# Two of eight attention weight tiles turned by VectorE and 16 transfers instead of TensorE

## The edit

Tiles 4 and 5 of each image are no longer transposed by TensorE. VectorE transposes each in 32x32 blocks within its groups of 32 partitions (`turn_blocks`, one instruction of 128x1024), into BLOCKS; 16 transfers of 64 KB from the sync queue, each of 32 partitions to 32 others, carry the blocks to their partitions in ETL (`blocks_home`); ScalarE then copies both tiles at once to ETH (`pair_hi`, 128x2048) and VectorE subtracts in place (`pair_lo`, 128x2048), both at t = 0 of the next image. ETL is laid out as [slice of 32 queries][j][32], so the product reads it with a stride. E has three slots for tiles in turn and two for BLOCKS, in place of four.

```diff
--- before.py
+++ after.py
@@ -220,7 +220,7 @@
         QH, QL = sb("QH", [P, N], F32R), sb("QL", [P, N], F32R)
         KH, KL = sb("KH", [P, N], F32R), sb("KL", [P, N], F32R)
         VH, VL = sb("VH", [P, TILES, P], F32R), sb("VL", [P, TILES, P], F32R)
-        E = sb("E", [P, 4 * N])
+        E = sb("E", [P, 5 * N])
         ETH = sb("ETH", [P, 2 * TILES * HALF], F32R)
         ETL = sb("ETL", [P, 2 * TILES * HALF], F32R)
         XTH, XTL = sb("XTH", [P, TILES, P], F32R), sb("XTL", [P, TILES, P], F32R)
@@ -262,6 +262,31 @@
         K3 = sb("K3", [K_ROWS, 2 * B], F32R)
         PS = ctx.enter_context(nc.psum_tensor("PS", [P, 8 * HALF], F32))
 
+
+
+        def e_tile(t):
+            n = (0, 1, 2, 0, 1, 2, 0, 1)[t]
+            return E[:, n * N:(n + 1) * N]
+
+        BLOCKS = E[:, 3 * N:5 * N]
+        BY_BLOCKS, BY_TENSOR = (4, 5), (0, 1, 2, 3, 6, 7)
+        TURNS = len(BY_TENSOR)
+
+        def turn(b, t):
+            return TURNS * b + BY_TENSOR.index(t)
+
+        def etl_rows(h):
+
+            return ETL[:, h * TILES * HALF:(h + 1) * TILES * HALF]\
+                .rearrange("p (s j n) -> p s j n", s=16, j=TILES)
+
+        PAIR = slice(TILES * HALF, TILES * HALF + 2 * N)
+        pair_raw = ETL[:, PAIR].bitcast(F32).rearrange("p (s j n) -> p s j n", s=8, j=TILES)
+
+        def pair_eth():
+            return ETH[:, TILES * HALF:2 * TILES * HALF].rearrange("p (j m) -> p j m", j=TILES)\
+                [:, :, 0:2 * P].rearrange("p j (s n) -> p s j n", n=32)
+
         eye = MISC[:, M_EYE:M_EYE + P]
         avg = MISC[:, M_AVG:M_AVG + P]
         QI, KI, VI = 0, 1, 2
@@ -296,7 +321,7 @@
 
         def late(name, shape, column):
             return nc.alloc_sbuf_tensor_at(name, shape, F32, offset=base + 4 * column)
-        A_XTF, A_HNH, A_HNL, A_QH, A_E, A_ETL = 0, N, 2 * N, 3 * N, 9 * N, 21 * N
+        A_XTF, A_HNH, A_HNL, A_QH, A_E, A_ETL = 0, N, 2 * N, 3 * N, 9 * N, 22 * N
         SYF = late("SYF", [P, F_END], A_XTF)
         GF = late("GF", [P, 2 * 4 * CH], A_HNH)
         V3 = late("V3", [P, P], A_HNH + 2 * 4 * CH)
@@ -321,6 +346,7 @@
             v_m2 a_mag p_c25 v_c25 p_hid v_hid p_par v_ml v_n2 g_nr a_lam v_ex a_ex p_sum v_k
             p_k3 a_k3 v_k3 g_g3z p_g v_g a_g3
             p_gx a_gx p_rt a_rt p_r3 a_r3 p_v3 a_v3 v_gf p_vt a_vth v_vtl
+            v_tb d_et a_hp v_lp
             a_kbh p_kh a_kh2 g_kx p_z v_o""".split()
         s = {n: sem(n) for n in names}
         d_kxx = [sem(f"d_kxx{n}") for n in range(B)]
@@ -375,10 +401,25 @@
             sp.dma_start(XTF[:], xt[0]).then_inc(s["d_xt"], 16)
             for b in range(1, B):
                 sp.dma_start(X[:, b * N:(b + 1) * N], x_v[b]).then_inc(s["d_xs"], 16)
+
+            def blocks_home():
+
+                for a in range(4):
+                    for g in range(4):
+                        to = ETL[32 * g:32 * g + 32, PAIR].bitcast(F32)\
+                            .rearrange("p (i s n) -> p i s n", i=2, s=4)[:, :, a]
+                        of = BLOCKS[32 * a:32 * a + 32, :]\
+                            .rearrange("p (i g n) -> p i g n", i=2, g=4)[:, :, g]
+                        sp.dma_start(to, of).then_inc(s["d_et"], 16)
+
+            sp.wait_ge(s["v_tb"], 2)
+            blocks_home()
             with sp.Fori(1, B) as b:
                 sp.wait_ge(s["g_hl"], 2 * b)
                 sp.dma_start(XTF[:], xt[bass.ds(b, 1), :, :].rearrange("a p n -> (a p) n"))\
                     .then_inc(s["d_xt"], 16)
+                sp.wait_ge(s["v_tb"], 2 * b + 2)
+                blocks_home()
             sp.wait_ge(s["g_vl"], 2 * B)
             sp.dma_start(SYF[:], synf).then_inc(s["d_synf"], 16)
 
@@ -474,28 +515,33 @@
                 for k in range(2):
                     if is_later(b) or t > 0:
 
-                        pe.wait_ge(s["v_lo"], 2 * (TILES * b + t) + k - 1)
+                        pe.wait_ge(s["v_lo"], 2 * turn(b, t) + k - 1)
                     for j in range(4):
-                        c0 = (t % 4) * N + (4 * k + j) * P
+                        c0 = (4 * k + j) * P
                         ins = pe.transpose(bank(ET_BANK + k)[:, j * P:(j + 1) * P],
-                                           E[:, c0:c0 + P], eye)
+                                           e_tile(t)[:, c0:c0 + P], eye)
                     ins.then_inc(s["p_tr"], 1)
 
             def values(b, h, c, pv=PV_BANK):
 
                 if c == 0:
-                    pe.wait_ge(s["v_lo"], 16 * b + 8 * h + 8)
+                    pe.wait_ge(s["v_lo"], 2 * TURNS * b + (8, 2 * TURNS)[h])
+                    if h == 1:
+                        pe.wait_ge(s["v_lp"], b + 1)
                     if pv == PV_BANK and (is_later(b) or h > 0):
                         pe.wait_ge(s["v_ol"], 2 * b + h)
                 if h == 0 and c == 0:
                     pe.wait_ge(s["g_vl"], 2 * b + 1)
                 if h == 0 and c == 2:
                     pe.wait_ge(s["g_vl"], 2 * b + 2)
+                o = bank(pv).rearrange("p (s n) -> p s n", n=32)
                 for j in (2 * c, 2 * c + 1):
                     e0 = (h * TILES + j) * HALF
-                    for n, (a, r) in enumerate(passes(VH[:, j, :], VL[:, j, :],
-                                                      ETH[:, e0:e0 + HALF], ETL[:, e0:e0 + HALF])):
-                        ins = mm(bank(pv), a, r, j == 0 and n == 0, j == TILES - 1 and n == 2)
+                    for n, (a, r) in enumerate(passes(
+                            VH[:, j, :], VL[:, j, :],
+                            ETH[:, e0:e0 + HALF].rearrange("p (s n) -> p s n", n=32),
+                            etl_rows(h)[:, :, j])):
+                        ins = mm(o, a, r, j == 0 and n == 0, j == TILES - 1 and n == 2)
                 if c == 3:
                     ins.then_inc(s["p_pv"], 1)
                 if h == 1 and c == 1:
@@ -546,7 +592,7 @@
                 pe.wait_ge(s["v_xl"], 2 * p + 2)
                 pe.wait_ge(s["d_ana"], 32)
                 features(0, bank(MISC_BANK))
-                pe.wait_ge(s["v_lo"], 2 * (TILES * b + 6) + 1)
+                pe.wait_ge(s["v_lo"], 2 * turn(b, 6) + 1)
                 features(1, bank(ET_BANK))
 
             def mixed_x(n, h):
@@ -660,7 +706,7 @@
                         if t >= 2:
                             pe.wait_ge(s["a_exp"], TILES * b + t - 1)
                         scores(b, t)
-                        if t >= 2:
+                        if t - 2 in BY_TENSOR:
                             transposes(b, t - 2)
                     if prev:
                         if t == 1:
@@ -874,7 +920,11 @@
 
             def exp(b, t):
                 act.wait_ge(s["v_mx"], TILES * b + t + 1)
-                act.activation(E[:, (t % 4) * N:(t % 4 + 1) * N], s_bank(t), ACT.Exp,
+                if t == 2 and is_later(b):
+                    act.wait_ge(s["v_tb"], 2 * b)
+                if t == 7:
+                    act.wait_ge(s["v_tb"], 2 * b + 1)
+                act.activation(e_tile(t), s_bank(t), ACT.Exp,
                                bias=NMX[:, t % 2:t % 2 + 1],
                                accum_out=RS[:, t % 4:t % 4 + 1]).then_inc(s["a_exp"], 1)
 
@@ -882,10 +932,14 @@
                 h, i = t // 4, t % 4
                 et = ETH[:, :].rearrange("p (h j n) -> p h j n", h=2, j=TILES)
                 for k in range(2):
-                    act.wait_ge(s["p_tr"], 2 * (TILES * b + t) + k + 1)
+                    act.wait_ge(s["p_tr"], 2 * turn(b, t) + k + 1)
                     act.activation(et[:, h, 4 * k:4 * k + 4, i * P:(i + 1) * P],
                                    bank(ET_BANK + k).rearrange("p (j n) -> p j n", j=4),
                                    ACT.Copy).then_inc(s["a_hi"], 1)
+
+            def pair_hi(p):
+                act.wait_ge(s["d_et"], 256 * p + 256)
+                act.activation(pair_eth(), pair_raw, ACT.Copy).then_inc(s["a_hp"], 1)
 
             def misc_hi(dst, done, n, out_sem):
                 act.wait_ge(s[done], n)
@@ -961,8 +1015,10 @@
                 for t in range(TILES):
                     if prev and t == 4:
                         misc_hi(XTH[:, 0:4, :], "p_xt", 2 * p + 1, "a_xh")
-                    if cur and t >= 2:
+                    if cur and t - 2 in BY_TENSOR:
                         et_hi(b, t - 2)
+                    if prev and t == 0:
+                        pair_hi(p)
                     if prev and t == 1:
                         et_hi(p, 7)
                         out_hi(p, 0)
@@ -1168,13 +1224,30 @@
 
             def et_lo(b, t):
                 h, i = t // 4, t % 4
-                etl, eth = (e[:, :].rearrange("p (h j n) -> p h j n", h=2, j=TILES)
-                            for e in (ETL, ETH))
+                eth = ETH[:, :].rearrange("p (h j n) -> p h j n", h=2, j=TILES)
                 for k in range(2):
-                    dve.wait_ge(s["a_hi"], 2 * (TILES * b + t) + k + 1)
```

(35 more changed lines are left out.)

## What the kernel has to compute

```python
q, k, v = (conv1x1(group_norm(x), w, b) for w, b in ((wq, bq), (wk, bk), (wv, bv)))  # b c n
att = jnp.einsum('bci,bcj->bij', q, k) * c ** (-0.5)
att = jax.nn.softmax(att, axis=2)                       # 1024 x 1024 for each image
out = jnp.einsum('bcj,bij->bci', v, att)
x = x + conv1x1(out, wp, bp)
# ... then the second layer: fft2, a 7x7 filter per image, a channel mix, ifft2, + x
```

## Where the time went without the edit

| | before |
|---|---|
| median of 3 runs | 403.53 us (403.33 to 403.85) |
| profiled execution, span | 402.1 us |
| TensorE matmul busy | 384.7 us, 96% |
| VectorE busy | 287.2 us, 71% |
| ScalarE busy | 242.4 us, 60% |
| GpSimd busy | 207.7 us, 52% |
| chain that ended last, shares | PE 75%, DVE 9%, ACT 8%, issue 5% |
| transfers | 22.76 MB, mean 57 GB/s |

### Its profile

How to read it: one execution, slowest core, us unless ns; L and a number is a source line. 1 busy time by engine, 2 the same in 40 slices (tenths; PEclk the granted TensorE clock), 3 DMA queues, 4 the chain that set the end, 5 groups by cost and what they waited for, 6 DMA issues and landing times.

```text
span 402.1 us, 6805 instructions
## 1 busy us (share of the span) xinstructions
PE 384.7 (96%) x2237; PEld 316.9 (79%) x2237; DVE 287.2 (71%) x555; ACT 242.4 (60%) x446; POOL 207.7 (52%) x151
## 2 busy tenths in 40 slices
PE   4969999999999999999999999999999999989996
PEld 2547688888888888888888888888888766679996
DVE  3769788869895989598868968885977434206564
ACT  1468667747774777566765756774776247464440
POOL 0076737825781587267636744682575131057560
PEclk9999999999999999999999999999999999999999
DMA  4910230010001001000100010001001335026786
GB/s 112 360 57 2 92 145 0 2 52 0 0 10 42 0 0 52 0 0 0 52 0 0 0 52 0 0 0 54 2 0 27 104 91 115 2 52 158 198 220 210
DMA packets 7647, 22.76 MB, mean 57 GB/s; under 512 B 1808, under 2 KB 2576, under 8 KB 7408
## 3 DMA queue, kind: packets, MB, share of 16 engines
q0 software_dynamic: 1952, 9.13, 9.7%
q1 hardware_dynamic: 4384, 12.77, 8.9%
q10 hardware_dynamic: 1296, 0.66, 0.6%
HBM read 14.17 MB, written 4.19 MB: 46 GB/s over the span
## 4 chain that ended last, share of the span: by engine, by line
PE 75%; DVE 9%; ACT 8%; issue 5%; DMA 1%; POOL 1%; DVEq 0%; ACTq 0%
PE PS L400 58%; PE PS L480 9%; PE PS L538 5%; ACT E L877 3%; PE PS L525 2%; DVE ETL L1176 2%; DVE NMX L1161 1%; ACT ETH L886 1%; DVE XTF L1125 1%; DVE HNL L1188 1%; DMA MISC<-in_misc 1%; ACT HNH L860 1%; DVE T L1198 1%; DVE GS L1094 0%; ACT E L908 0%
## 5 line engine op out<-in xcount | busy, mean ns | idle before, releaser
L1476 POOL TENSOR_TENSOR E<-E,RI 128x1024 f32<-128x1024 f32 x64 | 124.7, 1948 | 104.6 <-DVE RI L1166 104.6
L877 ACT ACTIVATE E<-PS,NMX 128x1024 f32<-128x1024 f32 x64 | 71.5, 1118 | 43.4 <-DVE NMX L1161 43.3
L886 ACT ACTIVATE ETH<-PS 128x512 fp32r<-128x512 f32 x128 | 69.6, 597 | 35.3 <-PE PS L480 34.9
L1161 DVE TENSOR_REDUCE NMX<-PS 128x1 f32<-128x1024 f32 x64 | 77.9, 1217 | 14.6 <-PE PS L400 14.5
L1176 DVE TENSOR_TENSOR ETL<-PS,ETH 128x512 fp32r<-128x512 f32 x128 | 82.0, 682 | 4.6 <-ACT ETH L886 3.8
L480 PE MATMUL PS<-MISC,E 128*128 128x128 f32 x512 | 67.4, 274 | 3.7 <-POOL E L1476 2.7
L480 PEld LDWEIGHTS PS<-MISC,E 128*128 128x128 f32 x512 | 58.7, 140 | 15.0 <-POOL E L1476 5.9
L400 PE MATMUL PS<-ETH,VH 128*128 128x512 f32 x128 | 54.2, 423 | 0.2 <-DVE ETL L1176 0.2
L400 PE MATMUL PS<-ETH,VL 128*128 128x512 f32 x128 | 50.3, 393 | 0.0
L400 PE MATMUL PS<-ETL,VH 128*128 128x512 f32 x128 | 50.0, 391 | 0.0
L400 PE MATMUL PS<-KH,QH 128*128 128x512 f32 x128 | 41.5, 405 | 1.7 <-ACT E L877 1.2
(11 more groups left out here) (187 smaller groups left out, 705.8 us busy)
## 6 DMA issues: line engine op xcount, KB each, us to landing
XTF<-in_xt SPq DMA_DIRECT2D x8, 512.0 KB, 3.3
GX<-X POOLq DMA_DIRECT2D x8, 512.0 KB, 4.6
X<-in_x SPq DMA_DIRECT2D x7, 512.0 KB, 8.0
out<-X SPq DMA_DIRECT2D x7, 512.0 KB, 4.7
ETH<-in_synh POOLq DMA_DIRECT2D x1, 1024.0 KB, 5.1
ETH<-in_gam POOLq DMA_DIRECT2D x1, 900.4 KB, 9.2
ANH<-in_anah POOLq DMA_DIRECT2D x1, 896.0 KB, 5.1
ANL<-in_anal POOLq DMA_DIRECT2D x1, 896.0 KB, 6.8
```

What stands on the lines that cost most here:

```text
L877: act.activation(E[:, (t % 4) * N:(t % 4 + 1) * N], s_bank(t), ACT.Exp, bias=NMX[:, t % 2:t % 2 + 1], accum_out=RS[:, t % 4:t % 4 + 1]).th ...
L886: act.activation(et[:, h, 4 * k:4 * k + 4, i * P:(i + 1) * P], bank(ET_BANK + k).rearrange("p (j n) -> p j n", j=4), ACT.Copy).then_inc(s[ ...
L1161: dve.tensor_reduce(NMX[:, t % 2:t % 2 + 1], s_bank(t), AX.X, ALU.max, negate=True)\
L1476: TT(e, e, RI[:, t % 4:t % 4 + 1].broadcast_to([P, N]), ALU.mult)\
```

## A guess before measuring

TensorE and VectorE were taken as level, the chain through VectorE binding. From 403.5 us, +7.7 for seven images, 1.5 given back by the first and about 1 for the last made 410.7; 409 was taken, range 396 to 421.

## Measured

Change in run time: +6.5%.

| | before | after |
|---|---|---|
| median of the runs that were timed together | 403.69 us (403.33 to 404.07, 4 runs) | 429.97 us (429.49 to 430.97, 4 runs) |
| ratio after / before | | 1.0653, 95% interval 1.0638 to 1.0668 |
| profiled execution, span | 402.1 us | 428.9 us |
| TensorE matmul busy | 384.7 us, 96% | 381.3 us, 89% |
| VectorE busy | 287.2 us | 302.6 us |

What follows compares the result with a forecast made beforehand.

Steps and rivals of the forecast that it cites:

- The 1 MB of transfers has some 12 us to land and should mostly hide: Transfers of blocks to their partitions: 1 MB per image has some 12 us to land and should mostly hide.
- about 1 us for the last image: Last image: with less work to hide the transfers, it costs about 1 us.
- 1.5 us given back by the first: First image: it has no such residual chain and may give back 1.5 us.
- The chain through VectorE: Previous image's second residual: TensorE's 1.8 us saving per image is spent waiting ahead of it unless VectorE gets there sooner.
- The strongest way to the other side: VectorE's work fits its idle stretches; TensorE keeps about 0.9 us in each of eight images: 396 us; chance of faster 0.25.
- Two block transposes at an estimated 1.2 us, less one eviction: VectorE from tile 5's maximum to the residual: adds 2.4 us, loses 1.3, fills 0.42 idle; net +0.7 us.
- The joined subtraction early in the next image: VectorE, 2.7 us: delays tile 7's eviction and the first output half; costs TensorE up to 0.9 us, 0.4 taken.
- The middle in sum: Seven images: +0.7 us from VectorE's chain and +0.4 us from the joined subtraction each, +7.7 us together.

## Looking back

### Why the prediction was wrong

The forecast was 409 us (396 to 421), slower; measured were 429.97 against 403.69 us. The direction and the mechanism of the middle images held. The main cause of the outcome was taken for nearly nothing: the sixteen transfers per image are issued one after another, 0.6 us each, so the last leaves some 10 us after the first, and they come too late in the second image and in the last. With four transfers in their place the kernel took 417.34 us: 12.6 of the 26.3 us are theirs.

The period is the time from one image to the next in the middle of the loop, 38.08 us before and 39.43 us after. What each part of the change costs, by the medians of kernels that differ in that part alone (added in this order; the kernel before took 403.7 us beside the first and the last of them and 404.1 us beside the others):

| part | from | to | cost |
|---|---|---|---|
| TensorE without 16 of 64 transposes per image | 403.70 us | 399.80 us | -3.9 us |
| joined copy and subtraction, 128x2048 | 399.80 us | 408.86 us | +9.1 us |
| two block transposes per image on VectorE | 408.86 us | 417.31 us | +8.5 us |
| sixteen transfers per image | 417.31 us | 429.97 us | +12.7 us |

The runs of one kernel lie 0.9 to 3.3 us apart, so a cost is good to about 1 us. Without the block transposes the sixteen transfers cost 12.2 us (421.01 against 408.86), so the parts add up in either order.

1. *"The 1 MB of transfers has some 12 us to land and should mostly hide"*, with about 1 us for the last image and 1.5 us given back by the first. This step failed, and it is what carried the time out of the range. The sixteen issues take 10.2 us in a middle image (284.46 to 294.66) and the last lands 2.0 us after its start, so the blocks are home 11.6 us after the second block transpose. In the middle that does hide: without any transfer the period was 39.38 us, with them 39.43. But in the second image ScalarE waited 7.6 us for them with the exponential of tile 0 behind it, and TensorE 4.9 us for that exponential; at the end of the last image TensorE waited 5.6 us. With the same megabyte in four transfers of 256 KB the kernel took 417.34 us, with none 417.31. So the bytes by themselves cost nothing; the number of transfers in series does. In the second image it works through a collision too: the last five transfers were issued while two loads of 896 KB ran, and landed after 5.3 to 7.3 us in place of 2.0, so that the last was home at 57.7 us and not at 53.6. Four transfers were issued and home before those loads began. What the collision costs in kernel time was not tried by itself. The Trainium skill, page DMA: Bandwidth & Descriptors, section Issuing engines are not separate DMA queues, has the time in which a sequencer initiates a transfer as usually small beside the transfer itself. For one transfer the trace agrees, with 0.6 us of issue against 2.0 us to landing; for sixteen on one queue the issues add up, to 10.2 us, and the landings overlap.

2. *The clock* stood in no term of the sum. TensorE ran at the full 2.4 GHz throughout before. After a gap of 2.5 us in TensorE's work the clock was granted at 0.51 from 44 to 47 us, near the lower level of 1.2 GHz; behind the gap of 4.9 us it was 0.61 and 0.70 over ten microseconds, and behind the one of 5.6 us it was 0.56 over five. An estimate from these rows, at 1 minus the granted clock: 1.5 + 2.0 + 1.5 + 2.2 = 7 us of full-speed work given up, included in the costs above. The first 1.5 us belong to the block transposes, for the same stretch is at 0.50 with four transfers or none. The other 5.7 us belong to the sixteen transfers: with four, the clock was granted in full from 50 us on (mean over the whole span 0.996, against 0.980). With the waits that went, 4.9 us and 5.6 less 2.6 us, they make 13.6 us, near the 12.6 us that came back. So a wait of 5 us was here paid in part a second time. Not every wait is: in the last image a wait of 2.5 us was followed by five microseconds at 0.50 in the kernel with neither transfers nor block transposes, and one of 2.6 us by the full clock in the kernel that had the block transposes and no transfers. The Trainium skill, page TensorE: Matmul & The Clock Gate, section What's actually happening, describes the two levels and that idleness brings the lower one back; the rows behind the long gaps agree with that.

3. *The chain through VectorE: what TensorE saves ahead of the residual is lost waiting.* Right, and stronger than forecast. 1.8 us fewer of transposes per image shortened the period by 0.54 us when nothing else was added. The path maximum of tile 5, exponential, HNL (the low part of the attention output), maximum and exponential of tile 6, reciprocal, residual (its result is T) does not run through the transposes that were taken out, and losing one eviction of 1.3 us shortened it by 0.6 us only (5.2 us from the start of HNL to the end of T, against 5.8), because its reciprocal then waits for the exponential of tile 6. The strongest way to the other side in the forecast, 396 us, was that TensorE keeps 0.9 us per image; with everything but its saving taken out it kept 0.54, and the kernel took 399.8 us. Nor did the first image give back more than the others: with only TensorE's saving left, the time from the middle of image 0 to the middle of image 1 fell from 33.74 to 33.16 us.

4. *Two block transposes at an estimated 1.2 us, less one eviction, for +0.7 us of period.* The estimate of one was good (1.25 us measured), and the gaps opened where forecast: ahead of the output projection, which HNL releases, and ahead of the residual's transposes. Both gaps are there without any block transpose (0.69 and 1.05 us), since TensorE arrives earlier, and grow to 1.29 and 1.49 with them. The block transposes alone added 1.04 us to the period (39.38 against 38.34).

5. *The joined subtraction early in the next image costs up to 0.9 us, 0.4 taken.* This term was too small as well, and its place was another. It took 2.29 us (2.7 forecast) and cost 0.80 us of period (38.34 against 37.54). It was expected to delay tile 7's eviction and the first output half; in fact it stands ahead of the reciprocal of tile 0, GpSimd's scaling of tile 0 waits for that reciprocal, and TensorE's transposes of tile 0 wait for the scaling: a gap of 1.05 us in place of 0.21. In the last image, where the joined steps stand ahead of tile 7's own split, they are exposed once more: TensorE waits 2.6 us there even without transfers. In all the joined steps cost 9.1 us, where the forecast had 2.8 us.

6. The middle in sum: forecast +1.1 us per image, measured +1.35 (39.43 against 38.08). For seven images that is 9.5 us, near the 7.7 us forecast. The missing 17 us are the first two images and the end of the last, for which the forecast had -0.5 us in sum (1.5 us given back, 1 us lost). The transfers explain 12.6 us of them, and some 4 us stay without any transfer, most of them at the joined steps of the last image.

### What to carry to other kernels

Cost a change at both ends of a pipelined loop by themselves: what hides behind the next image in the middle has nothing to hide behind in the last one, and a slack read from the middle says nothing of the others. Count transfers as well as bytes: sixteen in series on one queue held back data that four brought in time, the late ones met other loads, and whatever stands behind their wait in an engine's program order is late too. And before an engine is relieved, look for the path that ran level with it: here 1.8 us less work of the busiest engine was worth 0.5 us, and each instruction put on the path that ran beside it was paid in the period.

### What the runs showed of the hardware

- A transfer of 64 KB within SBUF, 32 partitions to 32 others in pieces of 1 KB, took 0.6 us to issue from the sync queue and landed 2.0 us after its issue (median of 128). One of 256 KB over 128 partitions took 0.62 us to issue and landed after 2.7 us (medians of 32). Between these two the issue time hardly depends on the size.
- Transfers of 64 KB that ran beside two loads of 896 KB landed 5.3 to 7.3 us after their issue, against 2.0 us.
- VectorE's transpose of 128x1024 float32 in 32x32 blocks took 1.25 us, as long as a row maximum of that size (1.21 us). The Trainium skill, page VectorE: DVE Perf Modes, section The three transpose paths, says that the engine transposes 32x32 blocks only and not a full 128x128; the sixteen transfers are the price of that here.
- The pass with the low part as its moving operand, read in pieces of 32 columns 1 KB apart, hardly changed its step: 235 ns from such a matmul of 128x512 to the next, against 227 ns with the low part in one piece (medians over the middle images).
